# Two-layer attention and mixture of experts on one core: batch 0's strips made by TensorE, wider product tiles, another order of loads and work

## What was changed

- Batch 0's strips are made by TensorE: a new weight table holds, for each group of four heads, 128 columns in strip order (every weight column three times), so that a product (`ds`) gives the strip rows at once. ScalarE rounds to the low part with a scale of 0 or 1 in each row (`dl`), VectorE takes the difference (`dh`) straight into the strip. There are 16 such triples, and no DRAM trip. The tables are loaded into the tiles of the second layer's values (`V1`), which are idle then.
- Batch 1's strips still make the trip, but are read into two of the second layer's strip tiles (`slot1`); a GpSimd step (`refill`) writes their rows of ones again.
- First-layer products span all 32 partitions of a strip (before 24 in `sa`, 26 in `sb`) and 32 columns in `va` (before 9); the second layer's `sb` spans 128 rows (before 98). The rows added hold zeros against ones; the columns added hold other heads' values, and what they give is not read.
- The first loads go in the order in which they are needed; the second layer's weights are issued behind batch 0's first rows.
- The planner has new offsets of the batches, biases, durations and limits, so that the order of all steps changes.

```diff
-         "V0": 2, "V1": 2, "negmax": 4, "rr": 2, "pair": 4, "norm": 16, "front": 1, "hold": 2, "turn": 1, "A": 5, "B": 4}
-MOST = 10
-BRIEF = ("S", "mhl", "G", "yT", "br", "X1")
-OFFSETS = [0, 16239, 32478, 48717, 64957, 81196, 96435, 112675]
-BIAS = {"r3": -1000, "vc": 7000, "rstd": -1000, "half": -8000, "pk": -8000, "gout": 1000}
+         "V0": 2, "V1": 2, "negmax": 4, "rr": 2, "pair": 4, "norm": 16, "front": 1, "hold": 2, "turn": 1, "A": 5, "B": 5}
+MOST = 9
+BRIEF = ("low", "S", "mhl", "G", "yT", "br", "X1")
+OFFSETS = [0, 8239, 24478, 40717, 56957, 75196, 88435, 96675]
+BIAS = {"r3": -2000, "vc": 5000, "rstd": -1000, "half": -12000, "pk": -8000, "hi": 5000, "ge": -1000, "tx": 9000, "stack1": 1000,
+        "back0": -17000, "w0": 7000, "yt": -3000, "ed": -8000, "mask": 1000, "r1": -4000, "pq": 3000, "nm": 8000, "lns": 8000,
+        "ea": -3000, "lnp": -3000, "dl": -8000, "r2": -8000}
 SWITCH = 20000
 SP_ISSUE = 600
+SP_LOAD = 1000
 LANDING = 2600
 TURN = 97
 WINDOW = 3413
-BUSY = 0.30
+BUSY = 0.38
 FILL = False
 SPARE, MARGIN, DUMMY = 700, 250, 215
 STICK = 2000
 CLAIM = True
 LATENCY = {"PE": 260, "ACT": 220, "DVE": 170, "POOL": 170, "SP": 0}
 WRITE = 3200
+OUT0 = 3600
 READ = 4500
 STACK1 = 3
-BY_DMA = ("load", "store", "out0", "back0", "stack1", "rows", "pair")
+DIRECT = 1
+BORROWS = 1
+BY_DMA = ("load", "weights", "store", "out0", "back0", "stack1", "rows", "pair")
 
 
 class Step:
...
     norm(0, [("load", ())], take=[("front", ())])
     turn(0, 0)
-    add("PE", "tx", (0,), 230, [("lns", (0,))], take=[("bank", ("tx", 0)), ("page", ("cT", 0))])
+    add("PE", "tx", (0,), 230, [("load", ())], take=[("bank", ("tx", 0)), ("page", ("cT", 0))], behind=[("lns", (0,))])
     add("ACT", "cc", (0,), 560, [("tx", (0,))], give=[("bank", ("tx", 0))])
-    for c in range(NC):
-        add("PE", "p0", (c,), 460, [("tc", (0,)), ("cc", (0,))], take=[("bank", ("p0", c))] + ([("stage", ("0",))] if c == 0 else []),
-            give=[("page", ("xT", 0)), ("page", ("cT", 0))], behind=[("p0", (0,))] if c else [])
-        add("ACT", "hi0", (c,), 380, [("p0", (c,))])
-        add("DVE", "lo0", (c,), 400, [("hi0", (c,))], give=[("bank", ("p0", c))])
-    for i in (0, 1):
-        add("SP", "out0", (i,), 3 * 640, [("lo0", (c,)) for c in range(NC)], take=[] if i else [("hold", ())],
-            give=[("stage", ("0",)), ("front", ())], behind=[("out0", (0,))] if i else [], late=WRITE)
+    if b < DIRECT:
+        for a in (0, 1):
+            for c in range(NC):
+                for i in (0, 1):
+                    add("PE", "ds", (a, c, i), 440, [("cc" if a * i else "tc", (0,))],
+                        take=[("bank", ("ds", a, c, i)), ("page", ("low", a, c, i))] + ([("slot0", (a,))] if c == i == 0 else []),
+                        give=[("page", ("cT" if a * i else "xT", 0))], behind=[("ds", (a, 0, 0))] if c or i else [])
+                    add("ACT", "dl", (a, c, i), 380, [("ds", (a, c, i))])
+                    add("DVE", "dh", (a, c, i), 400, [("dl", (a, c, i))], give=[("bank", ("ds", a, c, i)), ("page", ("low", a, c, i))]
+                        + ([("front", ())] if a * c * i else []))
+    else:
+        for c in range(NC):
+            add("PE", "p0", (c,), 460, [("tc", (0,)), ("cc", (0,))], take=[("bank", ("p0", c))] + ([("stage", ("0",))] if c == 0 else []),
+                give=[("page", ("xT", 0)), ("page", ("cT", 0))], behind=[("p0", (0,))] if c else [])
+            add("ACT", "hi0", (c,), 380, [("p0", (c,))])
+            add("DVE", "lo0", (c,), 400, [("hi0", (c,))], give=[("bank", ("p0", c))])
+        for i in (0, 1):
+            add("SP", "out0", (i,), OUT0, [("lo0", (c,)) for c in range(NC)], take=[] if i else [("hold", ())],
+                give=[("stage", ("0",)), ("front", ())], behind=[("out0", (0,))] if i else [], late=WRITE)
     add("PE", "w0", (), 870, [("tc", (0,)), ("cc", (0,))], take=[("bank", ("w0",)), ("V0", ())],
         give=[("page", ("xT", 0)), ("page", ("cT", 0))])
     add("ACT", "v0", (), 640, [("w0", ())], give=[("bank", ("w0",))])
     for a in (0, 1):
-        for i in (0, 1):
-            add("SP", "back0", (a, i), 640, [("out0", (0,)), ("out0", (1,))], behind=[("back0", (a, 0))] if i else [("back0", (a - 1, 1))] if a else [],
-                take=[] if i else [("slot0", (a,))], give=[("hold", ())], late=READ)
+        for i in (0, 1) if b >= DIRECT else ():
+            add("SP", "back0", (a, i), 450, [("out0", (0,)), ("out0", (1,))], behind=[("back0", (a, 0))] if i else [("back0", (a - 1, 1))] if a else [],
+                take=[] if i else [("slot1", ("first", a)) if b == BORROWS else ("slot0", (a,))], give=[("hold", ())], late=READ)
         for g in (0, 1):
             for c in (2 * g, 2 * g + 1):
-                add("PE", "sa", (a, c), 870 if a == 0 else 340, [("back0", (a, 0)), ("back0", (a, 1))],
+                add("PE", "sa", (a, c), 870 if a == 0 else 340, [("back0", (a, 0)), ("back0", (a, 1))] if b >= DIRECT else [("dh", (a, c, 0)), ("dh", (a, c, 1))],
                     take=[(x, ("sa", a, h)) for h in range(4 * c, 4 * c + 4) for x in ("bank", "A")] + ([("negmax", (a,))] if c == 0 else []),
                     behind=[("sa", (a, 0))] if c else [])
                 for h in range(4 * c, 4 * c + 4):
...
             for c in (2 * g, 2 * g + 1):
                 add("PE", "sb", (a, c), 285 if a == 0 else 340, [("rows", (a, g))],
                     take=[(x, ("sb", a, h)) for h in range(4 * c, 4 * c + 4) for x in ("bank", "B")] + [("probs", (a, c))],
-                    give=[("slot0", (a,))])
+                    give=[("slot0", (a,))] if b != BORROWS else [])
                 for h in range(4 * c, 4 * c + 4):
                     add("ACT", "ex", (a, h), 387 if a == 0 else 477, [("sb", (a, c))], give=[("bank", ("sb", a, h)), ("B", ("sb", a, h))], table="exp")
                 if a == 0:
                     add("POOL", "causal", (c,), 1300, [("ex", (a, 4 * c + j)) for j in range(4)])
+        if b == BORROWS:
+            add("POOL", "refill", (a,), 1300, [("sb", (a, c)) for c in range(NC)], give=[("slot1", ("first", a))])
...
             add("DVE", "yn", (a, t), 500, [("yt", (a, t))], give=[("bank", ("yt", a, t))])
+    if b == 0:
+        add("SP", "weights", (), 2 * SP_ISSUE, behind=[("rows", (0, 0))])
...
             asap[s.name, s.key] = start
+        for b in range(2, NB):
+            find["load", (b,)].behind.append(("out0", (b - 1, 1)))
...
+            k = PLAN.inst["slot1", quad]
+            return PLAN.nth["slot1", quad] - sum(PLAN.inst["slot1", (BORROWS, "first", a)] == k for a in (0, 1))
+
+        def strips_of(b, a):
+
+            if b == BORROWS:
+                return [tiles[PLAN.inst["slot1", (b, "first", a)]] for tiles in slot1]
+            return [tiles[PLAN.inst["slot0", (b, a)]] for tiles in slot0]
 
         def at(name, *key):
...
                 sp.dma_start(x_of(b)[:, :, :], dram_x[b]).then_inc(s, 16)
                 if b == 0:
-                    weights(0, s_w[0])
+                    half = NC * 2 * P
+                    sp.dma_start(strip_bias[:, :], strips[:, 2 * half:]).then_inc(s_bias0, 16)
+                    for a in (0, 1):
+                        sp.dma_start(strip_of(a), strips[:, a * half:(a + 1) * half]).then_inc(s_strips[a], 16)
+                        if a == 0:
+                            sp.dma_start(ctok_of(b)[:, :, :], dram_c[b]).then_inc(s, 16)
+                    part(0, s_w[0])
+                    part(1, s_w[1])
+                    sp.wait_ge(s_ones, 1)
+                    for tile in hold:
+                        for n in (0, 1):
+                            src = zeros_ones[n][:, :, :].rearrange("p c n -> p (c n)")
+                            sp.dma_start(tile[n, :, 3, :, :], src).then_inc(s_pads, 16)
+                    return
                 sp.dma_start(ctok_of(b)[:, :, :], dram_c[b]).then_inc(s, 16)
-                if b == 0:
-                    weights(1, s_w[1])
-                if b == 1:
-                    weights(2, s_w[2])
-                    weights(3, s_w[2])
+
+            def weights(b):
+                part(2, s_w[2])
...
-                    src = part[64 * i:64 * i + 64, :, :].rearrange("p c n -> p (c n)").bitcast(F32)
+                    stage = lo if term == 2 - i else hi
+                    src = stage[64 * i:64 * i + 64, :, :].rearrange("p c n -> p (c n)").bitcast(F32)
                     sp.dma_start(hold[k][i, :, term, :, :], src).then_inc(s_held[i][k], 16)
 
             def back0(b, a, i):
-                k = inst("slot0", b, a)
                 for s, v in still(sp, "out0", b, i):
                     sp.wait_ge(s, v)
                 if first(sp, "padded"):
                     sp.wait_ge(s_pads, 32 * len(hold))
-                if i == 0:
+                if b == BORROWS and first(sp, "filled1"):
+                    sp.wait_ge(s_fill1, 1)
+                if i == 0 and b != BORROWS:
                     vacated(sp, "slot0", b, a)
```

(134 more changed lines are left out.)

19 lines of the change are left out of this document (11 added, 8 removed).

## The computation

```python
def _L0_xattn_ref(x, cross_input, Wk, bk, Wq, bq, ...):      # B=8, T=256, C=128, CC=64, H=16, D=8
    q, k, v = _heads(x @ Wq + bq), _heads(x @ Wk + bk), _heads(x @ Wv + bv)
    att = jnp.einsum('bhqd,bhkd->bhqk', q, k) * scale
    att = jnp.where(causal[None, None], att, -jnp.inf)
    y = jnp.einsum('bhqk,bhkd->bhqd', jax.nn.softmax(att, axis=-1), v)
    qc, kc, vc = _heads(x @ Wcq + bcq), _heads(cross_input @ Wck + bck), _heads(cross_input @ Wcv + bcv)
    attc = jnp.einsum('bhqd,bhkd->bhqk', qc, kc) * scale
    y = y + jnp.einsum('bhqk,bhkd->bhqd', jax.nn.softmax(attc, axis=-1), vc)
    return y.transpose(0, 2, 1, 3).reshape(x.shape[0], T, C) @ Wp + bp
...
x = x + _L0_xattn_ref(_layernorm(x), ctx_512, ...)   # self (a=0) and cross (a=1) attention, 16 heads of 8
x = x + _L0_ffn_ref(_layernorm(x), ...)              # 15 experts (top 3) + 1 shared, relu
x = x + _L1_xattn_ref(_layernorm(x), ctx_512, ...)   # self (a=2) and cross (a=3) attention, 16 heads of 32, each with a gelu MLP
x = x + _L1_ffn_ref(_layernorm(x), ...)              # 64 experts (top 8) + 2 shared, silu
return x                                             # (8, 256, 128) float32
```

## Where the time went without the edit

| what | value |
| --- | --- |
| time, median of 3 runs | 1165.82 us (1160.87 to 1166.07) |
| the profiled execution | 1168.52 us, span 1166.8 us |
| TensorE (PE) busy | 1019.2 us, 87% of the span |
| VectorE (DVE) busy | 703.7 us, 60% |
| ScalarE (ACT) busy | 670.5 us, 57% |
| GpSimd (POOL) busy | 332.3 us, 28% |
| mean granted TensorE clock | 0.931 of full speed |

### Profiler output for the unedited kernel

The page is one execution under the profiler, slowest core; times in us unless marked ns, Lnnn a source line. Parts: engine busy times, 40 slices in busy tenths (PEclk is TensorE's granted clock), DMA queues, the critical chain, the costliest instruction groups (busy, mean ns, idle before and its releaser), DMA issues.

```text
span 1166.8 us, 24380 instructions
## 1 busy us (share of the span) xinstructions
PE 1019.2 (87%) x9564; PEld 791.3 (68%) x9564; DVE 703.7 (60%) x1956; ACT 670.5 (57%) x1446; POOL 332.3 (28%) x558
## 2 busy tenths in 40 slices
PE   3477878988999999999998869899999988998988
PEld 2234645757767766878886747675986875887877
DVE  4438283784894983876755853684855654556332
ACT  2062636547656648475675468448575565685753
POOL 4012231333521612352431222233233331231221
PEclk7566997999999989999999889899999999999999
DMA  7421414417155542065255513522543435435231
GB/s 255 142 85 47 155 51 122 140 53 212 49 141 161 143 98 64 29 151 141 74 117 145 158 42 80 186 76 65 124 136 80 93 92 131 114 88 127 71 95 60
DMA packets 47315, 128.14 MB, mean 110 GB/s; under 512 B 12640, under 2 KB 17760, under 8 KB 46944
## 3 DMA queue, kind: packets, MB, share of 16 engines
q1 hardware_dynamic: 35680, 88.82, 28.8%
q0 software_dynamic: 11520, 37.76, 10.7%
HBM read 60.47 MB, written 14.68 MB: 64 GB/s over the span
## 4 chain that ended last, share of the span: by engine, by line
PE 46%; DVE 19%; SPq 11%; ACT 10%; DMA 9%; issue 3%; POOL 2%; ACTq 0%; POOLq 0%; DVEq 0%
DVE t_negmax L1559 8%; PE bank L1202 8%; PE bank L1215 7%; SPq L745 5%; ACT t_probs L1384 5%; PE bank L1266 3%; PE bank L1089 3%; DMA t_pair<-in_pieces 3%; SPq L721 3%; PE bank L1052 3%; DMA t_slot1k<-t_stage_hi 3%; DVE t_negmax L1558 3%; PE bank L1115 3%; PE bank L1138 2%; PE bank L1293 2%
## 5 line engine op out<-in xcount | busy, mean ns | idle before, releaser
L1384 ACT ACTIVATE t_probs<-bank 128x512 f32<-128x512 f32 (+1 forms) x512 | 253.9, 590 | 95.5 <-PE bank L1089 48.5
L1559 DVE TENSOR_REDUCE t_negmax<-bank 128x2 f32<-128x512 f32 x384 | 240.1, 683 | 47.3 <-PE bank L1052 37.5
L1202 PE MATMUL bank<-t_page,t_pair 128*128 128x256 f32 x576 | 177.7, 410 | 14.1 <-DMA t_pair<-in_pieces 9.0
L1434 ACT ACTIVATE t_page<-bank,t_resident 128x256 f32<-128x256 f32 x288 | 128.5, 486 | 102.9 <-PE bank L1208 90.8
L1662 DVE TENSOR_TENSOR t_page<-bank,t_page 128x256 f32<-128x256 f32 x248 | 96.8, 419 | 114.4 <-ACT t_page L1434 110.4
L1215 PE MATMUL bank<-t_pair,t_page 128*128 128x128 f32 x1152 | 149.1, 276 | 0.0
L1215 PEld LDWEIGHTS bank<-t_pair,t_page 128*128 128x128 f32 x1152 | 139.3, 191 | 5.0 <-issue 2.5
L927 POOL DMA_DIRECT2D t_pair<-in_pieces x144 | 79.9, 557 | 194.5 <-PE bank L1215 194.5
L1208 PE MATMUL bank<-t_CS,t_pick 128*128 128x256 f32 x248 | 121.4, 489 | 0.0
L1202 PEld LDWEIGHTS bank<-t_page,t_pair 128*128 128x128 f32 x576 | 95.4, 201 | 34.9 <-DMA t_pair<-in_pieces 13.5
L823 POOL TENSOR_TENSOR t_rstd<-t_ve,t_minus_half 128x2 f32<-128x2 f32 x80 | 56.3, 708 | 167.4 <-DVE t_ve L1501 108.4
(11 more groups left out here) (148 smaller groups left out, 1691.9 us busy)
## 6 DMA issues: line engine op xcount, KB each, us to landing
t_pair<-in_pieces POOLq DMA_DIRECT2D x144, 256.0 KB, 3.4
t_slot1q<-t_stage_hi SPq DMA_DIRECT2D x128, 128.0 KB, 2.4
t_slot1k<-t_stage_hi SPq DMA_DIRECT2D x128, 128.0 KB, 2.4
hold<-t_stage_hi SPq DMA_DIRECT2D x32, 256.0 KB
t_slot0q<-hold SPq DMA_DIRECT2D x16, 512.0 KB, 4.6
t_slot0k<-hold SPq DMA_DIRECT2D x16, 512.0 KB, 5.5
t_slot1q<-t_stage_lo SPq DMA_DIRECT2D x64, 128.0 KB, 2.4
t_slot1k<-t_stage_lo SPq DMA_DIRECT2D x64, 128.0 KB, 2.5
```

The costliest lines, as they stand in the source:

```text
L1202: ins = pe.matmul(dst[:, 0:S], expert(b, m, e)[:, 0:C], page(b, "xT", (1, 6)[m])[:, :], start=True, stop=True)
L1384: return act.activation(probs[inst("probs", b, a, h // 4)][:, h % 4, 0:n], bank(b, "sb", a, h)[:, 0:n], ACT.Exp, scale=scale)
L1434: return act.activation(page(b, "G", m, e)[:, :], bank(b, "eu", m, e)[:, 0:S], f, bias=col(bias, e, 1))
L1559: return dve.tensor_reduce(to[:, 0:T, x], src[:, :].rearrange("p (t n) -> p t n", t=T), AX.X, ALU.max, negate=True)
```

## Forecast, written ahead of the run

TensorE was taken to bound the steady part, so gain had to come from the start: 22 us net from batch 0's strips plus 5 us from the rest, 1165.8 - 27 = 1139 us, 8 times in 10 between 1112 and 1160.

## Timing with the edit

Run time went down by 1.3%.

| | before | changed |
| --- | --- | --- |
| time, median | 1163.84 us (1160.87 to 1166.07, 4 runs) | 1147.12 us (1144.43 to 1151.37, 4 runs) |
| ratio, 95% interval | | 0.9869 (0.9827 to 0.9911) |
| profiled execution, span | 1166.8 us | 1146.5 us |
| mean granted TensorE clock | 0.931 | 0.955 |
| TensorE busy | 1019.2 us, 87% | 1008.6 us, 88% |

The kernel became 16.7 us faster. The interval of the ratio corresponds to 10 to 20 us. In a second comparison the changed kernel's median was 1151.07 us (11 runs), ratio 0.9893 (0.9859 to 0.9928), or 12.4 us. A run more than 1.5% above the fastest of its kernel is left out of medians and ratios; there was one, of the kernel with narrow products, at 1161.91 us.

A forecast was written before the change was run, and what follows sets the result against it.

The forecast's parts named there:

- strips made by TensorE: At the start, batch 0's strips skip the DRAM write and read-back; claimed net gain 22 us.
- wide products: Wide tiles leave the product count unchanged and may lift the clock in first-layer scores; within a joint 5 us.
- the trip's price: Batch 0's strips written to DRAM (7.79 us) and read back (3.21 us), with TensorE going on only at 39.30 us.
- added work on VectorE: Sixteen ScalarE and VectorE pairs replace four for batch 0: some 6 us more on VectorE, part of it on the path.
- The other parts: Second-layer weights behind batch 0's first rows, batch 1 borrowing idle slots, and wide tiles: together 5 us.
- The other side: New order of all eight batches cuts TensorE's steady share from 0.90 to 0.86: 42 us lost, near 1181 us; slower 0.08.

## Looking back

### Why the prediction was right, and 10 us too large

**Main cause.** The kernel is 16.7 us faster (1163.84 to 1147.12 us; 12.4 us in a second comparison) because batch 0's first scores start 20 us earlier (21.9 against 41.9 us), and a lead won there is kept for a thousand microseconds: 17.0 us at batch 0's first residual addition (77.5 against 94.5 us), and 17.0 at its last, 500 us on. With batch 0's strips sent through DRAM again and everything else as changed, the kernel took 1160.52 us: the first addition came 12.4 us later than in the changed kernel (89.9 us), the last of batch 0 12.9 us later, and the median was 13.4 us higher. The strips made by TensorE are 9 to 12 us of the gain by the ratios to the kernel before; the order, the loads, batch 1's borrowed tiles and the wide products together about 4 us (1 to 7).

**The direction and the mechanism were right.** The forecast said that the gain could only come from the start, since TensorE is nearly full in the steady part (180.69 of 200 us busy before, 185.57 after, from 500 to 700 us). The time of 1147.12 us lies in the forecast range of 1112 to 1160. The chances were set too high: 0.85 for faster and 0.07 for the same, where faster means by 2% or more. The measured 1.3% is clear of the noise, but below that.

**The size was not: 27 us forecast, 16.7 measured.** The term that was mis-sized is the strips made by TensorE: 22 us forecast net, 9 to 12 measured with the trip through DRAM put back alone. Two steps of it were wrong.

- It took the trip's end in the trace before (scores from 41 us on) as the trip's price. But the trip's writes stood in SyncE's queue behind loads and padding writes that the change moves anyway: before, the first write was issued at 21.30 us; with the trip kept and only the rest changed, at 14.68 us, and the scores started at 33.2 us in place of 41.9. So 8.7 us of the lead at the first scores belong to the loads and their order, and 11.3 to the strips.
- It let the scores start behind their own strips, near 12 us, 27 to 29 us earlier, and took off 5 to 7 us for the added work on VectorE. The first pair of ScalarE and VectorE steps did end at 12.4 us, but the new order issues all sixteen products first: TensorE makes them from 9.9 to 19.7 us, VectorE its part until 21.1 us, and the scores begin at 21.9.

That the lead at the first scores, 20.0 us, comes close to the 22 booked is luck: without the 8.7 us of the loads it would have been 11.3.

The other parts were booked with 5 us in sum, and came out at about 4 us (ratio 0.9968 with the trip put back; 4.6 us at batch 0's first addition). But that is a gain and a loss: the 8.7 us that the loads gave at the first scores shrank when the second layer's 3.6 MB, issued at 33.96 us right behind batch 0's first rows of maxima, held up the next rows. Those, 8 KB each, issued at 41.75 us, took 11.49 us to land, and TensorE waited 10.2 us. Before the change the longest such wait was 7.3 us, and with the trip put back 11.4: the differences of 2.9 and 4.1 us are about what is lost between the first scores and the first addition (20.0 to 17.0 us, and 8.7 to 4.6). With only these loads put behind batch 0's last rows, the wait fell to 2.8 and 3.6 us in two traces, and batch 0's first addition came 4.8 and 3.5 us earlier. Ten such runs had a mean 4.1 us under that of fifteen of the changed kernel, give or take 4.7. So the loss in the start is shown; that it reaches the end is likely, not shown.

**The wide products.** The forecast let them lift the clock, within its 5 us. With the products narrow again the kernel took 1149.21 us, a ratio to before of 0.9893, and the changed kernel's two ratios were 0.9869 and 0.9893: no difference that can be measured. The clock was somewhat lower (0.943 against 0.948 in the mean of the runs; 0.75 from 15 to 45 us in the one trace, against 0.83 to 0.90 in four traces with wide products), there in a stretch where VectorE, busy 26.82 of 30 us in the changed kernel, was the busiest engine.

**The other side** (a worse order in the steady part, which would have ended near 1181 us) did not come about: TensorE's share there rose from 0.90 to 0.93, at a granted clock of 0.95 in place of 0.96.

**What stays open.** How much a lead of less than 5 us is worth here. Runs of one kernel spread by 13 to 17 us, and two traces of the changed kernel, with other slow stretches of TensorE's clock, drifted 6 us apart between batch 0's first addition and the end (77.5 and 1143.4 us in one, 76.5 and 1148.8 in the other). What order, loads and batch 1's tiles do one by one was not tried, since the planner gives another order for each.

### What to carry to other kernels

Where one engine is full for nearly all of the run, look at what it waits for before it first gets full: here 11 us taken off the start of batch 0's scores took 9 to 12 us off the end, across 1100 us and seven more batches. Before a wait in the old trace is booked as the price of a step, look at what else stood in the queue ahead of it, and whether the change moves that too. Reckon the first useful result from the order in which the engines are given their work, not from the shortest dependency chain. And a small transfer that a critical engine waits for should not be queued behind megabytes that nobody needs yet: look at what lies ahead of it in the same queue at the time of its issue.

### What the runs showed of the hardware that was not expected

A granted clock of 1.00 at the start of a trace need not be full speed. With the trip put back, the windows view gives 1.00 from 15 to 45 us, though TensorE waited from 13.6 to 30.6 us for the strips; before the change it gives 0.53 there. But the same four products on the same line took, in the trace with the trip put back:

```profile
33.97 1.22 PE L1096 MATMUL bank<-t_resident,t_page 128*128 128x128 f32 x4
...
43.38 0.71 PE L1096 MATMUL bank<-t_resident,t_page 128*128 128x128 f32 x4
```

They start 0.21 us apart in the first row and 0.11 us apart in the second. So after the wait TensorE still worked at half the clock, and the first scores with it. The trace's records of the clock begin only at 35.7 us, and what lies ahead of the first record is shown as 1.00. In the other traces they begin at 12.9 to 15.2 us, so the sums of slow stretches and the mean clocks given here leave out the start, most of all with the trip put back.

Two traces of the changed kernel, with the same instructions in the same order, had slow stretches of 106 and 122 us in sum and spans of 1146.5 and 1151.8 us.
